# A third batch's row evacuated earlier, bias rows added by VectorE, and feed-forward blocks begun on three batches

## The edit

There are three parts.

First, `attended(2)` on ScalarE moves from behind the last heads' exponentials to just behind the step exponentials of turn 3. The copies to CTT wait bank by bank. On TensorE, `lags(3)` goes ahead of `transform(0)`; on VectorE, `last_powers` goes ahead of `modulate(0)`.

Second, the one-row bias matmuls go. The two FiLM biases are loaded as rows broadcast to all partitions (BFI and BFO, two loads of 512 KB), behind a wait for the last step magnitudes, whose area they take over. ScalarE multiplies them by the gate in four steps of 512 columns behind the CTT copies. VectorE adds them: `modulate` has four steps in place of two, and the scale of `film_out` is added and moved by VectorE in place of ScalarE's copy, into US, an area that also held an operand of the last powers. GpSimd adds the shift of `film_out` to XT ahead of time.

Third, the feed-forward layer uses all eight banks in turn, and its first two blocks are computed for three batches before the fourth batch's transposes, and for the fourth batch after.

```diff
-        G_IN, B_IN, BF = at(10240, D), at(10752, D), at(12800, D)
+        G_IN, B_IN = at(10240, D), at(10752, D)
+        BFI, BFO = at(29696, 2, D), at(30720, 2, D)
-        U, S_OUT = [at(35840 + 512 * n, D) for n in range(4)], at(35328, D)
+        U, US = [at(35840 + 512 * n, D) for n in range(4)], at(35328, D)
...
 # SyncE
-            for j in range(2):
-                load(BF[32 * j:32 * j + 1, :], I["b_film_in"][j * D:(j + 1) * D].unsqueeze(0), "ld_bf")
-                load(BF[64 + 32 * j:65 + 32 * j, :], I["b_film_out"][j * D:(j + 1) * D].unsqueeze(0), "ld_bf")
             eng.wait_ge(S_["cc_ps"], 3)
             load_ctx(3)
+            eng.wait_ge(S_["steps"], 4)
+            for v, a in ((BFI, "b_film_in"), (BFO, "b_film_out")):
+                load(v.rearrange("p a b -> p (a b)"), I[a].partition_broadcast(P), "ld_bf")
             eng.wait_ge(S_["masked"], NT - 2)
...
-            eng.wait_ge(S_["ct_ps"], 2)
+            eng.wait_ge(S_["ct_ps"], KD + 1)
...
 # GpSimd
             for b in range(1, B):
                 gains(b)
+            eng.wait_ge(S_["gate"], 4)
+            for b in range(B):
+                eng.tensor_tensor(XT[:, b, :], XT[:, b, :], BFO[:, 1, :], ALU.add).then_inc(S_["xtb"], 1)
...
 # ScalarE
                     if q == 3:
+                        attended(2)
                         eng.wait_ge(S_["nb"], 1)
                         eng.wait_ge(S_["masked"], NT - 3)
                         for b in range(B):
                             eng.activation(XL[:, b, :], XT[:, b, :], ACT.Identity, bias=NB2[:, b:b + 1],
                                            scale=RS2[:, b:b + 1]).then_inc(S_["xn"], 1)
-                        eng.wait_ge(S_["ld_bf"], 64)
-                        for r in (0, 64):
-                            eng.activation(BF[r:r + 1, :], BF[r:r + 1, :], ACT.Identity,
-                                           bias=c("one")[r:r + 1, :], scale=MG[r:r + 1, 0:1]).then_inc(S_["bf"], 1)
-                        for r in (32, 96):
-                            eng.activation(BF[r:r + 1, :], BF[r:r + 1, :], ACT.Copy,
-                                           scale=MG[r:r + 1, 0:1]).then_inc(S_["bf"], 1)
...
-                    if q >= 2:
+                    if 2 <= q < 4:
                         attended(q - 2)
...
-            eng.wait_ge(S_["ct_ps"], 1)
             eng.wait_ge(S_["masked"], NT - 4)
             for k in range(KD):
+                eng.wait_ge(S_["ct_ps"], k + 1)
                 eng.activation(CTT[:, k, 0:3 * T], PS[:, k, 0:3 * T], ACT.Copy, scale=MG[:, 0:1])\
                    .then_inc(S_["ct_sb"], 1)
+            eng.wait_ge(S_["ld_bf"], 32)
+            for v in (BFI, BFO):
+                eng.activation(v[:, 0, :], v[:, 0, :], ACT.Identity, bias=c("one"), scale=MG[:, 0:1])\
+                   .then_inc(S_["gate"], 1)
+                eng.activation(v[:, 1, :], v[:, 1, :], ACT.Copy, scale=MG[:, 0:1]).then_inc(S_["gate"], 1)
             attended_rows(3, range(4))
...
-            eng.wait_ge(S_["powers"], 4)
-            for b in range(B):
-                eng.wait_ge(S_["fo_ps"], b + 1)
-                eng.wait_ge(S_["x3"], b)
-                eng.activation(S_OUT, PS[:, 6, :], ACT.Copy).then_inc(S_["s_out"], 1)
-                if b:
-                    ffn_columns(b - 1)
-            ffn_columns(3)
+            for b in range(B):
+                ffn_columns(b)
...
-                eng.activation(GEL[:, f, :], PS[:, 4 + f % 4, :], ACT.Gelu, bias=B1[:, f:f + 1])\
+                eng.activation(GEL[:, f, :], PS[:, f % 8, :], ACT.Gelu, bias=B1[:, f:f + 1])\
...
 # VectorE
                 eng.wait_ge(S_["fi_ps"], b + 1)
-                link(tt(xl, PS[:, 0, :], xl, mul))
-                tt(xl, xl, PS[:, 1, :], add).then_inc(S_["x2"], 1)
+                link(tt(US, PS[:, 0, :], BFI[:, 0, :], add))
+                link(tt(xl, xl, US, mul))
+                link(tt(xl, PS[:, 1, :], xl, add))
+                tt(xl, xl, BFI[:, 1, :], add).then_inc(S_["x2"], 1)
...
+            last_powers()
+            eng.wait_ge(S_["powers"], 4)
+            eng.wait_ge(S_["gate"], 4)
             modulate(0)
-            last_powers()
             diagonal(3)
...
-                eng.wait_ge(S_["s_out"], b + 1)
+                eng.wait_ge(S_["fo_ps"], b + 1)
+                link(tt(US, PS[:, 6, :], BFO[:, 0, :], add))
+                eng.wait_ge(S_["xtb"], b + 1)
                 eng.wait_ge(S_["y_ps"], b + 1)
-                link(tt(U[1], PS[:, 4, :], S_OUT, mul))
+                link(tt(U[1], PS[:, 4, :], US, mul))
...
 # TensorE
-                for j in range(2):
-                    r = slice(row + 32 * j, row + 32 * j + 1)
-                    mm(PS[:, bank + j, :], c("ones")[r, :], BF[r, :], start=True, stop=False)
                 for j in range(2):
                     for k in range(KD):
                         last = mm(PS[:, bank + j, :], CTT[:, k, b * T:(b + 1) * T], w[k][:, j * D:(j + 1) * D],
-                                  start=False, stop=k == KD - 1)
+                                  start=k == 0, stop=k == KD - 1)
...
             film_in(0)
+            lags(3)
             transform(0)
-            lags(3)
             attended_rows(3, range(4))
...
+            def up(f, lo, hi):
+
+                for k in range(KD):
+                    last = mm(PS[:, f % 8, lo * T:hi * T], W1[:, k, f * P:(f + 1) * P], TT[:, k, lo * T:hi * T],
+                              start=k == 0, stop=k == KD - 1)
+                return last
+
             eng.wait_ge(S_["th_sb"], 3)
+            eng.wait_ge(S_["yf"], B)
+            eng.wait_ge(S_["ld_w1"], 16)
+            for f in range(2):
+                up(f, 0, 3)
             columns(3, 5, 0, "th_ps")
             eng.wait_ge(S_["x3"], B)
             eng.wait_ge(S_["th_sb"], B)
-            eng.wait_ge(S_["ld_w1"], 16)
             for f in range(HID // P):
-                if f >= 4:
-                    eng.wait_ge(S_["gelu"], f - 3)
-                for k in range(KD):
-                    last = mm(PS[:, 4 + f % 4, :], W1[:, k, f * P:(f + 1) * P], TT[:, k, :], start=k == 0, stop=k == KD - 1)
-                last.then_inc(S_["f1_ps"], 1)
+                if f >= 8:
+                    eng.wait_ge(S_["gelu"], f - 7)
+                up(f, 3 if f < 2 else 0, B).then_inc(S_["f1_ps"], 1)
```

More of the change, by code:

```diff
@@ L1314, in _, with film @@
                         lags(q - 1)
-            def film(b, w, bank, row, sem):
-                for j in range(2):
-                    r = slice(row + 32 * j, row + 32 * j + 1)
-                    mm(PS[:, bank + j, :], c("ones")[r, :], BF[r, :], start=True, stop=False)
+            def film(b, w, bank, sem):
                 for j in range(2):
@@ L1331, in film_in @@
                 eng.wait_ge(S_["ct_sb"], KD if b < 1 else KD + 1)
-                film(b, WFI, 0, 0, "fi_ps")
+                film(b, WFI, 0, "fi_ps")
             def film_out(b):
                 eng.wait_ge(S_["x3"], b)
-                film(b, WFO, 6, 64, "fo_ps")
+                film(b, WFO, 6, "fo_ps")
             def transform(b):
@@ L1360, in _ @@
                               start=j == 0, stop=j == KV - 1)
-            last.then_inc(S_["ct_ps"], 1)
+                last.then_inc(S_["ct_ps"], 1)
             eng.wait_ge(S_["ld_far"], 16)
-            eng.wait_ge(S_["bf"], 4)
             eng.wait_ge(S_["ld_wfi"], 16 * KD)
             film_in(0)
+            lags(3)
             transform(0)
-            lags(3)
             attended_rows(3, range(4))
```

## What the kernel has to compute

```python
attn = softmax over the 32 largest scores of each row, 4 heads   # c_t needs all heads of a batch
c_t = (attn.mean(axis=1) @ (ctx @ Wv)) * text_mask
x = layernorm(x_text, g_norm_in, b_norm_in)
scale_in, shift_in = split(c_t @ W_film_in + b_film_in, 2)
x = x * (1.0 + mod_gate * scale_in) + mod_gate * shift_in
y = s4d(x, ...)                                # long convolution: transform, product with the spectrum, inverse
scale_out, shift_out = split(c_t @ W_film_out + b_film_out, 2)
y = y * (1.0 + mod_gate * scale_out) + mod_gate * shift_out
xt = x_text + y
h = layernorm(xt, g_ffn, b_ffn)
xt = xt + gelu(h @ W1 + b1) @ W2 + b2          # 2048 hidden columns
out = layernorm(xt, g_norm_out, b_norm_out)
```

## Where the time went without the edit

| | |
|---|---|
| timed runs, us | 851.11, 854.78, 858.08 |
| profiled execution, us | 850.08 |
| its span from first to last instruction, us | 848.3 |
| granted clock of TensorE, mean | 0.883 |
| TensorE busy | 686.1 us, 81% |
| VectorE busy | 367.8 us, 43% |
| ScalarE busy | 273.7 us, 32% |
| GpSimd busy | 224.4 us, 26% |
| share of TensorE in the chain that ended last | 66% |

### One profiled run, no edit

The page is one execution under the profiler, slowest core; times in us unless marked ns, Lnnn a source line. Parts: engine busy times, 40 slices in busy tenths (PEclk is TensorE's granted clock), DMA queues, the critical chain, the costliest instruction groups (busy, mean ns, idle before and its releaser), DMA issues.

```text
span 848.3 us, 10061 instructions
## 1 busy us (share of the span) xinstructions
PE 686.1 (81%) x3836; PEld 314.3 (37%) x3836; DVE 367.8 (43%) x1164; ACT 273.7 (32%) x581; POOL 224.4 (26%) x142
## 2 busy tenths in 40 slices
PE   5968639747365799997999999976917999999997
PEld 2323314323233354443444444444413333333334
DVE  5987888878982214442000431064472111111104
ACT  2958588577774110012110001155110111001110
POOL 2489858549578300000000000000130000000003
PEclk9967669858586999997999999988957999999999
DMA  9961304205326071005005004000663899999944
GB/s 301 288 237 41 114 19 144 106 1 194 141 78 194 9 271 30 1 0 199 0 0 199 0 19 180 0 2 10 245 241 125 307 372 360 394 369 370 361 157 149
DMA packets 63369, 132.11 MB, mean 156 GB/s; under 512 B 8340, under 2 KB 18516, under 8 KB 62808
## 3 DMA queue, kind: packets, MB, share of 16 engines
q1 hardware_dynamic: 58920, 122.09, 40.1%
q0 software_dynamic: 1920, 6.29, 2.6%
q10 hardware_dynamic: 2480, 3.08, 1.1%
HBM read 121.03 MB, written 8.32 MB: 152 GB/s over the span
## 4 chain that ended last, share of the span: by engine, by line
PE 66%; ACT 12%; DVE 9%; DMA 6%; issue 3%; POOL 3%; SPq 1%; ACTq 0%; DVEq 0%; POOLq 0%
PE PS L1408 7%; PE PS L1323 7%; PE PS L1544 7%; PE PS L1414 7%; PE PS L1562 6%; PE PS L1174 4%; PE PS L1207 4%; PE PS L1431 3%; PE PS L1549 3%; DMA AR<-in_ctxT 3%; PE PS L1568 3%; PE PS L1250 3%; PE PS L1224 2%; DVE AR L930 2%; PE PS L1507 2%
## 5 line engine op out<-in xcount | busy, mean ns | idle before, releaser
L410 POOL TENSOR_TENSOR RS<-VE,CST 128x1 f32<-128x1 f32 (+1 forms) x18 | 11.2, 621 | 322.0 <-DVE VE L852 319.6
L1224 PE MATMUL PS<-AR,QT 32*128 32x512 f32 x128 | 44.8, 778 | 41.7 <-ACT AR L589 41.1
L1207 PE MATMUL PS<-AR,WK 128*128 128x512 f32 x96 | 56.8, 750 | 19.4 <-DMA AR<-in_ctxT 19.4
L889 DVE MAX8 KA<-AR 128x8 f32<-128x64 f32 x512 | 66.4, 210 | 2.3 <-issue 1.0
L1143 DVE COPY AR<-PS 128x512 f32<-128x512 f32 x10 | 6.8, 690 | 138.9 <-PE PS L1174 138.9
L556 POOL DMA_INDIRECT AR<-expert_rows,SLU x8 | 8.4, 1051 | 195.4 <-DMA expert_rows<-TT 193.3
L1408 PE MATMUL PS<-TT,AR 128*128 128x512 f32 x128 | 58.2, 619 | 1.6 <-issue 1.6
L1562 PE MATMUL PS<-AR,TT 128*32 128x512 f32 x512 | 56.4, 592 | 0.8 <-issue 0.8
L1323 PE MATMUL PS<-AR 128*128 128x512 f32 x128 | 57.1, 599 | 0.0
L1544 PE MATMUL PS<-AR 128*32 128x512 f32 x512 | 56.8, 595 | 0.0
L1414 PE MATMUL PS<-AR 128*128 128x512 f32 x128 | 55.5, 593 | 0.9 <-ACT AR L772 0.9
(11 more groups left out here) (285 smaller groups left out, 1182.7 us busy)
## 6 DMA issues: line engine op xcount, KB each, us to landing
AR<-in_w SPq DMA_DIRECT2D x32, 2048.0 KB, 11.7
AR<-in_ctxT SPq DMA_DIRECT2D x16, 768.0 KB, 8.1
AR<-in_ctx SPq DMA_DIRECT2D x16, 768.0 KB, 7.6
AR<-in_W SPq DMA_DIRECT2D x2, 4096.0 KB, 13.5
token_rows<-AR SPq DMA_DIRECT2D x1, 2560.0 KB, 11.2
AR<-token_rows SPq DMA_DIRECT2D x5, 512.0 KB, 7.0
X<-in_x SPq DMA_DIRECT2D x2, 1024.0 KB, 6.2
AR<-AR POOLq DMA_DIRECT2D x8, 256.0 KB, 5.6
```

The source lines that it names most:

```text
L889: last = eng.max(CAND[0][:, n, :], s[:, n * G // NCH:(n + 1) * G // NCH])
L1207: last = mm(PS[:, 4 + n % 2, :], WK[:, j, :], CXT[slot][:, j, :], start=j == 0, stop=j == KV - 1)
L1224: mm(PS[:, 2 * (k % 2) + j, :], QT[r, t], KT[b % 2][r, cols], start=True, stop=False)
```

## A guess before measuring

It took an almost unbroken TensorE chain from about 250 to 450 us as the bound; 9.1 + 7.4 + 6.2 = 22.7 us off 850.1 gave 827.4, raised to a predicted median of 830 us, range 817 to 840.

## Timing with the edit

The kernel now needs 2.6% less time.

The changed kernel has a median of 831.70 us (827.98 to 832.71, four runs), the kernel before, run beside it, one of 852.94 (850.10 to 858.08, four runs). The ratio is 0.9736, with a 95% interval of 0.9677 to 0.9795. Its profiled execution took 831.57 us, 829.7 of them span; that is 18.6 less span than before.

What follows compares the result with a forecast made beforehand.

Steps and rivals of the forecast that it cites:

- Part 1: Third batch's row and what follows, up to the last batch's rows: these begin earlier, 9.1 us won.
- The alternation of half sums and products: GpSimd's half sums (2.35 us each) and VectorE's last powers (1.22 each) take turns: powers end at 275.6, sums at 278.0.
- the first rival: No interference: VectorE's products slip between GpSimd's sums; gain about 29 us, 823 us in all; chance 0.2.
- L1359 was priced at 8.0: TensorE's values of three batches: start at 252.6, take 8.0 us instead of 10.96, hidden by the exponentials.
- The first FiLM product: On TensorE: 7.08 us at full clock, up to 3.5 more allowed, ending between 270.9 and 274.3.
- The bias loads: Two 512 KB loads on SyncE's queue: landed by 270, gate steps done by 273, at no cost.
- The second rival: Clock keeps falling: 1.2 GHz through the last batch's transform and rows, again at the feed-forward's start; 836 us, chance 0.18.
- Part 2: Bias rows leave TensorE: seven later FiLM products each lose 1.06 us of one-row products, 7.4 us won if VectorE keeps pace.
- the sign that the loop has no gap over 1 us: In the changed profile, TensorE's FiLM loop was to show no gap over 1 us.
- the slower rival: VectorE becomes the bound of the FiLM loop and the clock falls: 39 us more, 890 us; chance 0.03.
- Part 3: From the last inverse to the end of the first feed-forward layer: 59.4 us instead of 65.7, 6.2 us won.
- That split: The 4.7 us between profiled execution and median before: the new median was put half as far above its own sum.

Runs made afterwards that it cites:

- E5: The changed kernel without the three VectorE products of the last powers, a marker in their place; 824.15 us in one execution.
- E4: The changed kernel with the last two heads' sums on VectorE, GpSimd's later gains held back and TensorE's order changed; 821.20 us.
- E1: The early third-batch row, bank-wise copies and new step order alone, on the kernel before, bias rows staying on TensorE; 841.77 us against 854.78.
- E2: The feed-forward change alone (eight banks, first two blocks on three batches first) on the kernel before; 850.12 us against 854.78.
- E6: The changed kernel with GpSimd's eight gathers of expert rows held until TensorE's last expert product is done; 833.90 us.

## Afterwards

### Why the prediction was right

Predicted 830, measured 831.7; the predicted gain was 22.7 us of span up to the end of the first layer, and 22.3 were there.

**Part 1** held in mechanism and nearly in size: 8.7 us (45.05 - 36.34) against 9.1. The alternation of half sums and products, which no row of before showed for a tensor_tensor, came out step by step: powers ending at 275.74 (275.6 forecast), sums at 277.96 (278.0), modulation at 280.17 (280.7). E5 and E4 show the cause by taking away one side and then the other; the first rival, no interference, is out. The Trainium skill ("SBUF — State Buffer", "Who interferes with whom") says that a VectorE instruction with two SBUF inputs contends with a GpSimd instruction that reads SBUF, and that one with at most one SBUF input, outside the modes that use both ports, does not. The rows now agree for tensor_tensor too: 3.25 against 1.22 with two SBUF operands, and no delay with one operand in PSUM (E1, 0.68 and 0.69 beside a working GpSimd).

That the sum came so near is partly luck. The execution was 1 us late, and the gain is counted from the end of the step exponentials. Counted from there, the modulation ended 1.5 us sooner than forecast (28.8 against 30.3): a turn of the two engines took 3.3 us and not 3.5, and the modulation's own steps 4.4 and not 5.1. The lower clock then gave back 1.2 us in the transform and 0.6 in the rows. These errors cancel to 0.4.

Terms that were off but hidden: L1359 was priced at 8.0 and took 10.57, as the clock had fallen already (0.50 for 252 to 256); ScalarE's last copy ended at 264.65, or 263.7 without the shift of 1 us, still inside the forecast of 263.7 to 264.2. The first FiLM product then ran at full clock, 7.11, inside its bounds. The bias loads, allowed 12 us, landed after 6.0 and 6.9; the gates were through at 269.0.

The second rival, the clock, came true in its first half: the transform took 3.78 where I had allowed half of that extra, and the rows began at 284.01 against 283.3. Its second half did not: the feed-forward began at 1.00 (367 to 374).

**Part 2** brought 8.6 where 7.4 stood. I counted the one-row products' own 1.06 us; but a product behind them is also longer by 0.2: 7.06 to 7.08 (the first of them in the earlier trace rows), against 6.87 (13.73 for two) without them. Six times 1.26 is 7.6; the last product, which starts behind a wait for VectorE, took 7.13 where it and its one-row products took 1.13 and 7.07, 1.1 less: 8.6. That wait is 2.3 us long (355.89 to 358.21), so the sign that the loop has no gap over 1 us failed by its letter; but before it stood at the same place and was as long (371.15 to 373.44), and the forecast overlooked it there. No new gap opened, VectorE kept pace, and the slower rival fell.

**Part 3** was 59.7 against 59.4 us, and E2 confirms it by itself.

**The end** was not in the sum at all. The last expert product gave 5 us back to gaps, 3.6 of them in the span. The change does not touch that stage, and every profile with the gathers in their old place but that of before has such gaps, E1 and E2 too, which share no edit. So they are probably not the change's; an execution of before with gaps was not profiled, so this is not shown. They may also be much of the 4.7 us between the profiled execution of before and its median, which I had split in half without a reason. That split is the second piece of luck: the sum of 827.4 missed the profiled execution (831.57) by 4.2, and the 2.6 us added to it, for another cause, hid more than half of that. An execution of before with the gaps would have been the better base; that the medians differ by 21.2 and the profiled executions by 18.5 fits this.

### What to carry to other kernels

Before a step is moved into another engine's idle time, look at what GpSimd and VectorE do at that moment: here, work with two SBUF operands on both ran in turns, and the remedy that paid was to give all of it to the faster engine (E4). In a fixed order, put what waits for the earliest producer first; one line moved was worth 5 us in its stage. And compare profiled executions only after checking that a stretch the change does not touch takes the same time in both.

### What the runs showed of the hardware that was not expected

TensorE's last expert product takes 3.66 us with GpSimd's gathers held back (E6) and 8.2 to 8.8 while they run (the changed kernel and E1 to E5), the first 39 to 49 of its 64 instructions in one run and the others in bursts of 2 to 14, with gaps of 0.3 to 0.8 us. Yet in the profiled execution of before the gathers began as long ahead of the product as in the changed kernel (3.6 us), and it took 3.66:

```profile
828.30 1.00 POOL L556 DMA_INDIRECT AR<-expert_rows,SLU  x1 [193.31 <-DMA expert_rows<-TT]
```

So the gathers beside it are not enough. Whether it is the transfers, their descriptors or the supply of TensorE's instructions that collides was not separated and stays open.

One-row products cost more than their own time: the 16 instructions of a FiLM product behind four one-row instructions take 7.07 us, without them 6.87 in a chain of two. What costs the 0.2 was not tried.
